# Reordering four engines' work inside the first attention of a fused two-layer kernel

**Profiler page.** How to read it: one execution, slowest core, us unless ns; L and a number is a source line. 1 busy time by engine, 2 the same in 40 slices (tenths; PEclk the granted TensorE clock), 3 DMA queues, 4 the chain that set the end, 5 groups by cost and what they waited for, 6 DMA issues and landing times. The chain is left out here.

```text
span 613.5 us, 11815 instructions
## 1 busy us (share of the span) xinstructions
PE 537.9 (88%) x3456; PEld 373.2 (61%) x3456; DVE 422.1 (69%) x1474; ACT 385.1 (63%) x828; POOL 263.4 (43%) x249
## 2 busy tenths in 40 slices
PE   3788799897887977997996999999999888999997
PEld 2456566575665653775885566666566555776764
DVE  3276666757766876662764888888888675778864
ACT  2667577876775753563684778678778754455443
POOL 5345455644652883375624503220021403554543
PEclk9689999999998998897998999999999998999999
DMA  9799999899986994454422210220410101000000
GB/s 267 226 332 316 279 288 319 271 306 271 284 244 204 275 325 144 120 174 125 113 57 73 74 42 20 45 61 1 131 35 13 24 1 40 1 18 0 20 17 18
DMA packets 106990, 85.46 MB, mean 139 GB/s; under 512 B 7440, under 2 KB 102672, under 8 KB 106800
## 3 DMA queue, kind: packets, MB, share of 16 engines
q1 hardware_dynamic: 97456, 76.89, 42.8%
q0 software_dynamic: 2192, 4.72, 2.6%
q10 hardware_dynamic: 7280, 3.09, 1.8%
HBM read 39.86 MB, written 36.44 MB: 124 GB/s over the span
## 5 line engine op out<-in xcount | busy, mean ns | idle before, releaser
L273 POOL TENSOR_TENSOR a_Tm<-a_T,a_rowmax 128x512 f32<-128x512 f32 (+1 forms) x58 | 85.0, 1470 | 89.8 <-DVE a_rowmax L348 86.6
L1616 DVE TENSOR_REDUCE a_nmax<-bank 128x2 f32<-128x512 f32 x128 | 87.2, 696 | 21.4 <-PE bank L1841 13.7
L1738 ACT ACTIVATE a_PT<-bank 128x512 f32<-128x512 f32 x128 | 73.9, 609 | 36.9 <-PE bank L1858 36.8
L348 DVE CUSTOM_DVE_ANT_0 a_T<-bank,a_tr 128x128 f32<-128x128 f32 (+1 forms) x256 | 74.8, 353 | 16.6 <-PE bank L647 13.9
L497 ACT COPY a_qe<-bank 128x512 f32<-128x512 f32 x96 | 54.9, 596 | 33.5 <-PE bank L636 28.1
L2522 PE MATMUL bank<-m_s_xparts,m_s_parts 128*128 128x512 f32 x216 | 67.7, 450 | 0.9 <-PEq L2007 0.9
L1858 PE MATMUL bank<-a_qm,a_kmask 128*128 128x256 f32 x256 | 62.4, 326 | 1.7 <-DVE a_qm L1625 1.1
L505 ACT ACTIVATE a_PT<-bank 128x512 f32<-128x512 f32 x96 | 54.7, 610 | 14.5 <-PE bank L656 13.8
L656 PE MATMUL bank<-identity,a_Tm 128*128 128x128 f32 x384 | 53.8, 275 | 10.4 <-ACT a_PT L505 7.2
L2204 POOL TENSOR_TENSOR m_s_hid<-m_s_scaled,m_s_bcS 128x512 f32<-128x512 f32 x32 | 41.2, 1291 | 49.4 <-DVE m_s_scaled L2342 43.2
L1858 PEld LDWEIGHTS bank<-a_qm,a_kmask 128*128 128x128 f32 x256 | 41.8, 189 | 26.8 <-issue 17.2
(11 more groups left out here) (215 smaller groups left out, 1121.6 us busy)
## 6 DMA issues: line engine op xcount, KB each, us to landing
relative_scores<-a_qe SPq DMA_DIRECT2D x32, 512.0 KB, 5.3
a_tr<-relative_scores SPq DMA_DIRECT2D x32, 512.0 KB, 6.4
relative_scores<-a_qe SPq DMA_DIRECT2D x32, 256.0 KB, 4.9
a_tr<-relative_scores SPq DMA_DIRECT2D x32, 256.0 KB, 5.4
a_kmask<-a_kst SPq DMA_DIRECT2D x64, 128.0 KB, 2.4
m_s_xt<-m_slots SPq DMA_DIRECT2D x22, 128.0 KB, 2.2
m_slots_out<-m_s_ys ACTq DMA_DIRECT2D x22, 128.0 KB, 1.9
m_slots<-m_s_zeros SPq DMA_DIRECT2D x6, 384.0 KB, 7.4
```

Of the source, the lines that this page charges most:

```text
L273: nc.gpsimd.tensor_tensor(Tm[:, g % 2, :, c], T[:, g % 2, :, c], rowmax[:, g % 2, t, :].unsqueeze(2).to_broadcast([P, HH, P * (t + 1)]), A ...
L348: ins = nc.vector.tensor_tensor_reduce(out=T[:, g % 2, hh, c], in0=src[:, k * n:k * n + n], in1=tr[:, g, hh, c], scale=1.0, scalar=LOWEST, ...
L1616: nc.vector.tensor_reduce(nmax[:, g % 2, f // 2, c:c + QUAD + 1:QUAD], score_bank(u, f)[:].rearrange("p (h j) -> p h j", j=S), AX.X, ALU.m ...
L1738: nc.scalar.activation(PT[:, g % 2, f].rearrange("p j i -> p (j i)"), stb[f % 2][:], ACT.Exp, scale=SCALE).then_inc(pt_ready, 1)
```

**Starting point.**

- time, median of 3 runs: 614.25 us (613.98 to 615.53)
- the profiled execution's own time: 615.35 us
- its span: 613.5 us
- TensorE busy: 537.9 us (88%)
- VectorE busy: 422.1 us (69%)
- ScalarE busy: 385.1 us (63%)
- GpSimd busy: 263.4 us (43%)
- DMA queue of SyncE: 76.89 MB, 42.8% of 16 engines' span

**Reference program.**

```python
q = (layernorm(x) @ Wq.T + bq);  k = (ctx @ Wk.T + bk);  v = (ctx @ Wv.T + bv)   # 16 heads of 8
QEr  = einsum('bhsd,ld->bhsl', q, Er)
attn = (einsum('bhsd,bhtd->bhst', q, k) + skew(QEr)) / sqrt(8)
attn = softmax(where(causal, attn, -inf))
x = x + einsum('bhst,bhtd->bhsd', attn, v)
# next: x + top-2-of-8 experts(layernorm(x)); a second attention; x + top-2-of-16 experts
```

**Modification.** VectorE: the routing piece behind group 0's scores now stands ahead of the fourth stack, not behind it. ScalarE: in the seventh batch two pieces of routing (the gate and the copy of the ranks) stand ahead of the third exponential of the batch before; the second relative copy of group 2 stands behind two exponentials of group 1. TensorE: the weighted product of the previous batch's group 2 moves from behind the keys' last chunk to ahead of the third score product of group 0; the first relative product of group 1 moves ahead of the third transposes of group 0. No work is added or removed.

```diff
--- before.py
+++ after.py
@@ -416,8 +416,9 @@
                 scores(b, p, 0)
                 if more:
                     stack(b + 1, 1 - p, 2)
+                routing(b, 0)
+                if more:
                     stack(b + 1, 1 - p, 3)
-                routing(b, 0)
                 scores(b, p, 1)
                 if further:
                     statistics(b + 2, p)
@@ -529,11 +530,11 @@
                     exps(b - 1, 3, two)
                 if more:
                     chunk(b + 1, 2)
-                if begun:
-                    exps(b - 1, 3, third)
                 if b == 6:
                     next(ahead["scalar"])
                     next(ahead["scalar"])
+                if begun:
+                    exps(b - 1, 3, third)
                 if more:
                     chunk(b + 1, 3)
                     relative(b + 1, 0, two)
@@ -551,8 +552,10 @@
                 if begun:
                     oT(b - 1, 1)
                 if more:
-                    relative(b + 1, 2, two)
+                    relative(b + 1, 2, range(1))
                 exps(b, 1, two)
+                if more:
+                    relative(b + 1, 2, range(1, 2))
                 if b == 4:
                     next(ahead["scalar"])
                 if more:
@@ -704,6 +707,8 @@
                     transposed(b - 1, 3, two)
                 if more:
                     chunk(*n, 2)
+                if begun:
+                    weighted(b - 1, 1 - p, 2)
                 scores(b, p, 0, third)
                 if more:
                     lend(b + 1, 4)
@@ -711,8 +716,6 @@
                     transposed(b - 1, 3, third)
                 if more:
                     chunk(*n, 3)
-                if begun:
-                    weighted(b - 1, 1 - p, 2)
                 scores(b, p, 1, two)
                 if more:
                     relative(*n, 0, range(1))
@@ -722,9 +725,10 @@
                 scores(b, p, 1, third)
                 if more:
                     relative(*n, 0, third)
+                    relative(*n, 1, range(1))
                 transposed(b, 0, third)
                 if more:
-                    relative(*n, 1, two)
+                    relative(*n, 1, range(1, 2))
                 if begun:
                     weighted(b - 1, 1 - p, 3)
                 if (b + 1, 10) in LENT:
```

**Forecast.** Pace was taken as set by TensorE, ScalarE and VectorE handing banks to each other, with DMA queues full early. Terms 1.5 + 0.7 + 2.0 + 0.8 = 5.0 us, less a fifth, 4.0 us: 610.3 us, range 607.4 to 613.3.

**After the run.** Faster: a run takes 0.55% less time than it did.

The changed kernel takes 611.72 us (median of 20 runs, 608.64 to 613.97), the kernel before 615.62 us in the same comparison (20 runs, 612.14 to 620.79). The ratio is 0.9945, with a 95% interval of 0.9927 to 0.9963: about 3.4 us (0.55% of 615.62) faster. The ratio leaves out slow executions and is not the quotient of the two medians, which lie 3.9 us apart. The forecast was 4.0 us faster, 610.3 us. Single runs of one kernel spread by 5 to 9 us here, so the places where the time went are read from the traces, and the verdicts on parts from the ratios.

The account below looks back on a forecast made before the run.

Parts of the forecast that it names:

- The exponentials and the relative product: First attention, six batches: relative product fills a 0.45 us wait, sooner exponentials shorten a like one; 3 us, 1.5 kept.
- The halving for "DMA and later waits": Six batches of the first attention: of 3 us only 1.5 kept, because DMA and later waits take the rest.
- Full DMA queues: Early first attention, share 1.01: a TensorE wait removed there need not come back whole.
- The routing piece and the ranks: Fifth batch 0.7 us back; seventh 2.0 us from VectorE's idle time and 0.8 us from the ranks' wait.
- The weighted product moved ahead: Fills the 0.69 us wait before the third score product, takes 0.86 us, next hand-over no sooner; nothing alone.
- A fifth off: Taken from the 5.0 us sum for what the eighth batch's waits for transfers absorb, leaving 4.0 us.
- The other side: Stack four, masked keys and transfer start 2 us later, weighted product delays seven batches 0.2 us: 616.5 us; slower 0.08.

**Why the prediction was right in its time and wrong in its parts.**

The main cause: nearly all of the gain comes from one edit on ScalarE, the two exponentials of group 1 ahead of the second relative copy of group 2. With that edit alone the kernel took 612.19 us beside 614.76 us, ratio 0.9945 (0.9916 to 0.9974), the same ratio as the whole change; with everything but that edit it took 615.36 us, ratio 1.0016 (0.9988 to 1.0045). Before, the exponentials stood in ScalarE's program behind that copy. It took half a microsecond itself in every batch, and on top it waited 0.6 to 0.8 us for an earlier store of its buffer in the first, third and fifth batches and 0.70 us for TensorE's product in the second. TensorE waited for the exponentials: 7.2 us in nine waits, of which the edit alone left 1.5 us in three.

The Trainium skill, in "PSUM — Partial Sum Buffer", section "Engine vs sequencer instructions", says that ScalarE's, VectorE's and GpSimd's queues are strict FIFO. The trace agrees: a copy sat idle for 0.80 us for its store, and exponentials with their input in place followed it at once.

Point by point:

- **The exponentials and the relative product filling waits of 0.45 to 0.5 us, 3 us in all, of which 1.5 us were kept.** The mechanism was right for the exponentials, the term was too small. It measured 3.4 us with ScalarE's edit alone. 0.5 us in a batch was the right size where the copy waited for nothing (the fourth and sixth batches came out 0.49 and 0.50 us shorter in the trace with that edit alone). The first, third and fifth gave 1.25, 0.99 and 0.79 us, since the copy had waited for its store there too, and the second nothing. The rows chosen came from the sixth batch and did not show this: its wait at these transposes was 0.52 us, those of the first three 1.39, 1.31 and 1.11 us. The halving for "DMA and later waits" was the larger error: these six batches gained 4.0 us in the trace, where 3 us were counted and 1.5 kept. Full DMA queues (share 1.01 from 82 to 114 us) were read as a bound on the gain. They did not stop it: with ScalarE's edit alone the same window moved 316 GB/s where before it moved 303. Stores took 5.8 us from issue to landing in the window from 27 to 105 us and 4.2 us in that from 155 to 200 us (median, the 512 KB ones), which would make the waits for them longer early on; that link was not tested.
- **The routing piece and the ranks, 0.7 us in the fifth batch and 2.0 + 0.8 us in the seventh, 3.5 us.** This is the step that failed. With VectorE's piece ahead of stack four (its fourth stacking of queries and keys) and the ranks copied sooner, and nothing else, the kernel gained 0.9 us, ratio 0.9986 (0.9959 to 1.0013). VectorE's idle time was used as forecast, and the wait for the ranks went. What was missed is a second reader's duty: stack four also empties the ring's bank, and the next batch's second relative product needs that bank. With the piece ahead of it, TensorE waited for stack four, 0.89 us in the fifth batch and 1.13 us in the seventh. The waits at these places fell by 0.15 + 1.4 us, not by 3.5 us. The forecast also left out that the wait for the ranks had a cost behind it: in the kernel before the granted clock was 0.50 from 192 to 194 us, right after that wait, and four key products took 2.04 us, not 1.10. The edit took that away, but there was a clock of 0.72 from 196 to 198 us in its own trace.
- **The weighted product moved ahead, counted as nothing alone.** Right that the filled wait comes back: the next group's third score product stood 9.65 us behind the query products that open the batch, before 9.61 us. But TensorE's two moves alone (this one and the first relative product of group 1 ahead of the transposes) took 615.79 us, ratio 1.0029 (1.0002 to 1.0056), 1.8 us worse; and the change without them was 5.5 us faster than before (0.9911, 0.9876 to 0.9946), with them 3.4 us (0.9945, 0.9927 to 0.9963). Both comparisons point the same way, each only just.
- **A fifth off for what the eighth batch's waits for transfers absorb.** Seen in part. The batch's first score products waited 1.08 us for the masked keys' transfer before, 2.41 us after. The size of that term was not isolated.
- **The other side, 616.5 us, by stack four and the masked keys' transfer coming later.** Stack four does hold up TensorE, but through the ring's bank, and by 2.00 us at most in one batch; the masked keys' transfer was issued 18.5 us behind the query products that open the seventh batch (197.38 - 178.91), before 21.2 us (204.47 - 183.26). The whole was not slower.

So a sum of 5.0 us cut to 4.0 us met a measured 3.4 us because an oversized term (3.5 for 0.9 us), an undersized one (1.5 for 3.4 us) and one left out (-1.8 us) cancelled. That the time came so near is luck in good part. The three parts alone add up to 3.4 + 0.9 - 1.8 = 2.5 us, within the intervals of 3.4 us.

What stays open: how ScalarE's gain divides. By the batches of one trace about 2.5 of 4.0 us are the copy's own half microsecond and 1.5 us the waits for stores; no test confirms it. With a fifth buffer and no change of order the kernel took 613.03 us beside 615.01 us, ratio 0.9968 (0.9937 to 1.0). In its trace, that of its longest execution, TensorE's waits behind the copy fell by 2.4 us in the three batches in which a store had held it, but one of 3.07 us in the second batch left the sum at 6.8 us for 7.2. Open too is why TensorE's moves cost anything. In the traces the cost shows in the two batches in which VectorE's piece behind the first group moves: with the moves alone the fifth batch took 26.51 us and the seventh, up to the eighth's first score product, 29.62 us, before 25.85 and 28.96 us; in the whole change they took 26.50 and 27.46 us, without the moves 25.38 and 26.73 us. A low clock was seen in the fifth batch with the moves alone and with the whole change, and there not in the kernel before or in the change without them; with the moves and the routing but without ScalarE's edit it was not in the fifth batch but in the second and the sixth (0.50 from 74 to 76 us, 0.66 from 175 to 180 us), and the change without the moves had one too, in its seventh batch (0.63 and 0.51 from 192 to 196 us). That it is the cause was not tested.

**What to carry to other kernels.**

When an engine that works in program order serves two streams, put the one that others wait for ahead of any instruction that waits for a transfer or for a hand-over, and look for the longest such wait over all stages, not at a typical stage. Before an instruction is delayed into idle time, list everything that its end releases: here a stack fed both the next scores and a bank's refill. Filling a wait on one engine gives nothing if the hand-over behind it is set by another engine, and a test of each part alone shows which edit of a bundle should be kept. Before a trace is set against a median, look at the time of the very execution that it shows.

**What the runs showed of the hardware.**

In the fifth batch the granted clock of TensorE fell without a halt of more than 1.8 us. With TensorE's moves alone, it was busy 0.43 us of the 2 us from 140 us, at a granted clock of 1.00; in the following two windows of 2 us, busy all the time, the clock was 0.60 and 0.54, which is mostly the lower of its levels (1.2 GHz of 2.4), and four transposes took 1.00 us, where in the kernel before they took 0.60 us. In the kernel before TensorE was busy 0.44 us of the same 2 us and stayed at 1.00, with another distribution of work around it: 2.00 us busy in the 2 us ahead of that, for 1.63 us with the moves. In the whole change it was busy 1.27 and 1.03 us in two windows from 134 us, and the clock was then 0.57 and 0.58 for 4 us. No fall came from 188 us in the whole change, where it was busy 0.47 and then 1.26 us of 2 us and the clock stayed at 1.00. So none of these single figures tells when the clock falls.

A wait can cost more than its length in this way. In the second batch TensorE waits for ScalarE's copies and exponentials, from about 69 us on, in every kernel. In three of the five kernels in which the copy stands ahead of the exponentials the clock then fell; here with the routing piece and the ranks alone:

```profile
70.00:72.00 2.00, 0.47 (x1) 0.19 (x1) 0.00 (x0) 0.76 (x2) 1.76 (x1) 1.00 0.88 302
72.00:74.00 2.00, 0.95 (x9) 0.98 (x10) 0.00 (x0) 2.00 (x5) 0.00 (x0) 1.00 0.62 143
74.00:76.00 2.00, 2.00 (x12) 1.31 (x13) 1.47 (x6) 0.38 (x1) 0.00 (x0) 0.50 1.04 311
```

That batch took 28.3 us with the routing edit alone and with everything but ScalarE's edit, and 27.35 us with the fifth buffer; it took 26.1 us in the kernel before, where the clock stayed at 1.00 after 0.47 and 0.94 us busy in the same windows. In none of the three kernels with ScalarE's edit did the clock fall there, and the batch took 25.4 to 26.15 us. One trace of each kernel is too few to say whether the edit prevents it, or how much of the gain in the medians this is.
